# A gated cross-attention and LoRA-FFN block on eight cores: bundled loads, fp32 queries for the first two tiles, whole-tile transposes of the maxima, half-height masks and a new order of calls

## The chip, the cores and the metric

One Trainium2 chip, eight cores. Each core works on two of the sixteen batches, without talking to the others. The metric is the device time in microseconds of the slowest core; lower is better. Times inside an execution are counted from the start of its span.

## The reference, cut to what matters

Per batch there are 512 rows of x with 256 numbers, and 64 context rows. The block is a cross-attention with 16 heads of 16, then an FFN of 1024 whose hidden layer gets a rank-4 term of the expert that a gate picks per row. Both are added through a tanh gate.

```python
def xattn(q_in, ctx, mask, Wq, bq, Wk, bk, Wv, bv):
    q = split_heads(q_in @ Wq.T + bq)          # 16 heads of 16
    k = split_heads(ctx @ Wk.T + bk)
    v = split_heads(ctx @ Wv.T + bv)
    scores = einsum('bhqd,bhkd->bhqk', q * 0.25, k)
    scores = scores + ((1.0 - mask) * -10000.0)[:, None]
    return einsum('bhqk,bhkd->bhqd', softmax(scores), v)

def ffn(x, gate_W, gate_b, wi_W, wi_b, wo_W, wo_b, lora_A, lora_B):
    top1 = argmax(softmax(x @ gate_W.T + gate_b))
    base = x @ wi_W.T + wi_b
    for i in range(8):
        lora = (x @ lora_A[i].T) @ lora_B[i].T
        out += (top1 == i) * (relu(base + lora) @ wo_W.T + wo_b)

x = x + tanh(g_xattn) * xattn(layernorm(x), ctx, mask, ...)
x = x + tanh(g_ffn) * ffn(layernorm(x), ...)
```

## The kernel before, in words

A core's 1024 rows are four tiles u = 0..3 of 256 rows (two subtiles of 128); tiles 0 and 1 are the first batch, 2 and 3 the second. SBUF and PSUM are laid out by hand, and so is the order of work: each engine's block defines small functions and then lists their calls. Engines meet only through semaphores (a call waits at its head, an instruction counts up at its end), and each engine works its list strictly in order. That list is what sets the order of the work.

Precision is kept by splitting fp32 values into a high part in fp32r and the rest, so that a product is three fp32r matmuls (high by high, high by low, low by high). The split of a PSUM result is a copy by ScalarE (high) followed by a subtraction by VectorE (low), `split_x`, `split_queries`, `split_x1`, `hiddens`.

A tile's attention: statistics on VectorE (`statistics_x`, L1024), the inverse root on GpSimd (`rstd_x`, L375), normalising on ScalarE (L499), transposes on TensorE (`turn_x`, L640), split, `queries` (L649, twelve matmuls of 256 columns), split, `scores_for_max` (L664: for each subtile two mask matmuls of 512 columns, L685, and four score matmuls, L690), maxima on VectorE (L1044, four reductions), transposes of the maxima (`turn_max`, L695, per subtile four fp32 matmuls that each write a strip of 32 partitions, L701), then the scores again, keys by queries (`score_bias` L704, `scores` L713, `less_maxima` L725), exponentials on ScalarE (L522), `values` (L737), `context_out` on ScalarE (L527), `turn_context` (L752), and on VectorE `attended` (L1054: reciprocal, product, residual sum) and the statistics of x1. The mask term is built by ScalarE and VectorE from 64 rows: the high part in rows 0:64 of bT, the low part in rows 64:128 (L469, L986); tiles 0 and 1 use all 128 rows in L685, tiles 2 and 3 two halves of 64.

A tile's FFN: `turn_x1` (L761), split, `gate` (L768), `routing` on VectorE (L1078), `turn_lowrank` (L783), eight hidden tiles of 128 (`hidden_base`, six matmuls each, L806 to L808; `hidden_lowrank`, one, L816), `hiddens` on ScalarE and VectorE, `output` (L825, for each of two subtiles 24 matmuls, L834 to L836), and on VectorE the final sum (L1117), which SyncE stores.

PSUM is two sets of four banks; ATT and FFN say which set a tile's stage takes, and `set_free` makes a stage wait for the one before it in that bank. TensorE's list interleaves tiles: attention of 0 and 1, FFN of 0 with attention of 2, FFN of 1 with attention of 3, FFN of 2 and 3. Ahead of everything it runs seven matmuls on ones (`keep_warm`, L602) while the first loads are under way. Weights need preparing: wq, wi and wo split by ScalarE and VectorE or GpSimd, and `weight_sums` (TensorE L626, ScalarE L480) column sums of wi that go into three rows of the low-rank weight; `gate` of tile 0 waits for them.

All loads come from SyncE's queue in this order: x 0, the packed small constants, x 1, the key bundle (context and Wk), x 2, wq, wv, wo_b and bv (each one row, broadcast to 128 partitions), mask 0 and 1, wi 0 and 1, x 3, the low-rank weight (102 rows), wo.

Of the kernel before, what the change touches and what calls it, by code (L numbers as in the profile page):

```python
# [51 lines left out]
PACK = C_GB + E  # L52

# [12 lines left out]
def build(nc, x, kbundle, maskT, wqT, pack, wvT, bv, wiT, woT, lowT, wo_b, y):  # L66
    with ExitStack() as ctx:
# [6 lines left out]
        def sem(name):  # L74
            return ctx.enter_context(nc.semaphore(name))

        kb_raw = sb("kb_raw", [P, KT * NB * SK + KT * D])
        ctx_raw = kb_raw[:, 0:KT * NB * SK].rearrange("p (k n) -> p k n", k=KT)
        wk_raw = kb_raw[:, KT * NB * SK:].rearrange("p (k n) -> p k n", k=KT)
        wq_raw, wv_raw = sb("wq_raw", [P, KT, D]), sb("wv_raw", [P, KT, D])  # L80
        packed = sb("packed", [P, PACK])
# [3 lines left out]
        bv_b, wob_b = sb("bv_b", [P, D]), sb("wob_b", [P, D])  # L85
        wi_raw, wo_raw = sb("wi_raw", [P, KT, F]), sb("wo_raw", [P, FT, D])
        lb_raw = sb("lb_raw", [P, F])
        bt, bm = sb("bt", [SK, U * T]), sb("bm", [SK, U * T])
# [7 lines left out]
        bT, bT2 = sb("bT", [P, U * T], F32R), sb("bT2", [P, U * T], F32R)  # L96
# [16 lines left out]
        xn = sb("xn", [P, NT, D])  # L113
# [3 lines left out]
        nm, mr = sb("nm", [P, U, NT, PR]), sb("mr", [P, 2, T], F32R)  # L117
# [7 lines left out]
        ve1, ri1, me1, sh1, ve2, ri2, rt = (sb(n, [P, U, NT]) for n in ("ve1", "ri1", "me1", "sh1", "ve2", "ri2", "rt"))  # L125
# [9 lines left out]
        k_in, q_in, pack_in, v_in, bv_in, lb_in, wo_in, wob_in = (  # L135
            sem(n) for n in ("k_in", "q_in", "pack_in", "v_in", "bv_in", "lb_in", "wo_in", "wob_in"))
# [6 lines left out]
        bt_done, bT_hi, bT_done, bT_again = sem("bt_done"), sem("bT_hi"), sem("bT_done"), sem("bT_again")  # L143
        tanh_done, bv_done, bq_done, wob_done = (sem(n) for n in ("tanh_done", "bv_done", "bq_done", "wob_done"))
# [6 lines left out]
        stat1, aggr1, var1 = Events(sem("stat1"), NT), Events(sem("aggr1"), NT), Events(sem("var1"), 2)  # L151
        rstd1, shift1 = Events(sem("rstd1")), Events(sem("shift1"))
        xn_done = Events(sem("xn_done"), NT)
        xT_full, xh_done, xl_done = Events(sem("xT_full")), Events(sem("xh_done")), Events(sem("xl_done"))
# [3 lines left out]
        mT_full, mT_done = Events(sem("mT_full")), Events(sem("mT_done"))  # L158
        sT_full, pT_done = Events(sem("sT_full"), PT), Events(sem("pT_done"), PT)
        pv_full, cT_done = Events(sem("pv_full"), 2), Events(sem("cT_done"), 2)  # L160
        c_full, rs_done, on_done, x1_done = (Events(sem(n)) for n in ("c_full", "rs_done", "on_done", "x1_done"))
# [6 lines left out]
        gate_full, gate_hi, gate_read = Events(sem("gate_full")), Events(sem("gate_hi"), NT), Events(sem("gate_read"))  # L168
# [3 lines left out]
        h_full, hh_done, hl_done = (Events(sem(n), FB) for n in ("h_full", "hh_done", "hl_done"))  # L172
        o_full, o_read = (Events(sem(n), NT) for n in ("o_full", "o_read"))
# [11 lines left out]
        def turned_ps(u):  # L185
            return banks[ATT[u]][0]

        def q_ps(u):
            return banks[ATT[u]][1]

        def smax_ps(u, i):
            return banks[ATT[u]][(2, 3, 0, 1)[i]]

        def nmT_ps(u):
            return banks[ATT[u]][2]
# [39 lines left out]
        k_ps = [banks[1][2][:, 0:NB * SK], banks[1][3][:, 0:NB * SK]]  # L235
        v_ps = banks[1][1][:, 0:D]
        g_ps = banks[0][2][:, 0:GW]
# [12 lines left out]
        def _(sp):  # L250
# [9 lines left out]

            def load_pack():
                sp.dma_start(packed[:, :], pack).then_inc(pack_in, DMA)
# [53 lines left out]
        def _(pool):  # L316
# [85 lines left out]
            def output_scale(a):  # L402
                if a == 0:
                    pool.wait_ge(tanh_done, 1)
# [820 lines left out]
```

## Time and profile before

| | us |
|---|---|
| median of three runs (116.88, 116.88, 118.47) | 116.88 |
| span of the profiled execution, slowest core (core 7) | 114.6 |
| spans of the eight cores | 111.8 to 114.6 |
| TensorE busy on core 7 | 102.2 |
| VectorE, ScalarE, GpSimd busy | 65.4, 47.6, 35.4 |

The page profiles one execution. Its own device time is not listed apart from the three runs; beside the median of 116.88 its span of 114.6 leaves 2.3 us for what lies around the span. A TensorE record of a fp32 or fp32r matmul lasts longer than its distance to the next, since matmuls overlap: the distance between starts is what a matmul costs.

### The profile page before, as it was taken

The page shows a single profiled execution, that of the slowest core. Times are in us where ns is not written, and L with a number is a line of the kernel's source. Part 1 is how long each engine was busy: PE and PEld are TensorE (multiplying, and loading weights), DVE is VectorE, ACT ScalarE, POOL GpSimd, SP SyncE. Part 2 cuts the span into 40 slices and gives each one's busy share as a digit, 9 for nine tenths or more (in the row PEclk, how much of TensorE's full clock was granted, in tenths as well). Part 3 has the DMA queues.
Part 4 walks back from the last instruction along what each step waited for, and adds up shares of the span by engine and source line. Part 5 has one row for each costly group of instructions (what it writes and reads, how often), then busy time and mean ns, then how long its engine had stood idle before and what let it go on. Part 6 is the DMA issues. An engine that isn't in the chain of part 4 may idle for free.

```text
span 114.6 us, 2494 instructions; the slowest of 8 cores (111.8 to 114.6 us)
## 1 busy us (share of the span) xinstructions
PE 102.2 (89%) x991; PEld 90.0 (79%) x991; DVE 65.4 (57%) x180; ACT 47.6 (42%) x90; POOL 35.4 (31%) x90
## 2 busy tenths in 40 slices
PE   4826979999695796999999999999999999999990
PEld 4615866677353795897979999988989999999990
DVE  3336679995089893874038864960818755407211
ACT  4143978418955953245730345053440720124200
POOL 6637502898207924904000060050000640000000
PEclk9995589999999869999999999999999999999999
DMA  2886799730000000000010100000101000101011
GB/s 72 133 274 159 198 344 277 179 137 3 6 0 0 3 0 0 6 0 0 6 46 0 46 0 6 0 0 0 49 3 46 0 6 3 46 0 46 6 46 46
DMA packets 3304, 6.27 MB, mean 55 GB/s; under 512 B 502, under 2 KB 1782, under 8 KB 3164
## 3 DMA queue, kind: packets, MB, share of 16 engines
q1 hardware_dynamic: 3292, 6.10, 19.0%
q8 instruction: 8, 0.13, 0.5%
q14 instruction: 4, 0.03, 0.1%
HBM read 5.05 MB, written 1.05 MB: 53 GB/s over the span
## 4 chain that ended last, share of the span: by engine, by line
PE 78%; DMA 9%; ACT 4%; SPq 3%; DVE 2%; issue 2%; DVEq 0%; ACTq 0%
DMA bv_b<-bv 9%; PE ps L834 7%; PE ps L806 7%; PE ps L807 7%; PE ps L808 7%; PE ps L836 7%; PE ps L835 7%; PE ps L710 4%; PE ps L816 4%; PE ps L685 4%; PE ps L758 4%; PE ps L722 3%; PE ps L747 3%; PE ps L690 2%; PE ps L637 2%; PE ps L701 2%
## 5 line engine op out<-in xcount | busy, mean ns | idle before, releaser
L806 PE MATMUL ps<-x1h,wi 128*128 128x256 f32 x64 | 19.2, 300 | 0.0
L834 PE MATMUL ps<-wo,hh 128*128 128x256 f32 x64 | 18.8, 293 | 0.0
L807 PE MATMUL ps<-x1l,wi 128*128 128x256 f32 x64 | 18.7, 292 | 0.0
L808 PE MATMUL ps<-x1h,wi 128*128 128x256 f32 x64 | 18.5, 290 | 0.0
L836 PE MATMUL ps<-wo,hl 128*128 128x256 f32 x64 | 18.0, 281 | 0.0
L835 PE MATMUL ps<-wo,hh 128*128 128x256 f32 x64 | 17.9, 280 | 0.0
L543 ACT ACTIVATE hh<-ps 128x512 fp32r<-128x512 f32 x16 | 9.5, 599 | 13.4 <-PE ps L816 13.3
L1117 DVE SCALAR_TENSOR_TENSOR x<-ps,rt,x 128x256 f32<-128x256 f32 x8 | 3.9, 483 | 18.1 <-PE ps L836 18.1
L1110 DVE SCALAR_TENSOR_TENSOR hl<-ps,hh 128x512 fp32r<-128x512 f32 x16 | 10.8, 686 | 4.9 <-ACT hh L543 4.9
L806 PEld LDWEIGHTS ps<-x1h,wi 128*128 128x128 f32 x64 | 12.8, 200 | 0.1
L808 PEld LDWEIGHTS ps<-x1h,wi 128*128 128x128 f32 x64 | 12.8, 201 | 0.0
L807 PEld LDWEIGHTS ps<-x1l,wi 128*128 128x128 f32 x64 | 12.8, 200 | 0.0
L834 PEld LDWEIGHTS ps<-wo,hh 128*128 128x128 f32 x64 | 12.1, 188 | 0.7 <-issue 0.4
L835 PEld LDWEIGHTS ps<-wo,hh 128*128 128x128 f32 x64 | 12.1, 189 | 0.0
L836 PEld LDWEIGHTS ps<-wo,hl 128*128 128x128 f32 x64 | 12.0, 188 | 0.0
L525 ACT ACTIVATE pT<-ps 128x512 f32<-128x512 f32 x16 | 8.5, 604 | 5.5 <-PE ps L732 5.5
L1050 DVE TENSOR_REDUCE nm<-ps 128x8 f32<-128x512 f32 x16 | 10.1, 683 | 0.8 <-PE ps L690 0.7
L386 POOL TENSOR_SCALAR ve<-mv 128x2 f32<-128x2 f32 x4 | 0.9, 222 | 30.8 <-DVE mv L1071 30.8
L413 POOL TENSOR_TENSOR x<-x,wob_b 128x256 f32<-128x256 f32 x8 | 5.7, 735 | 10.6 <-PE ps L637 10.6
L816 PE MATMUL ps<-ucT,loraB 102*128 102x256 f32 x32 | 8.5, 292 | 0.0
L530 ACT ACTIVATE cT<-ps 128x512 f32<-128x512 f32 x8 | 4.4, 602 | 6.3 <-PE ps L747 6.3
L637 PE MATMUL ps<-ident,xn 128*128 128x128 f32 x16 | 3.2, 335 | 3.6 <-ACT xn L503 3.6
(136 smaller groups left out, 222.3 us busy)
## 6 DMA issues: line engine op xcount, KB each, us to landing
xt<-x SPq DMA_DIRECT2D x4, 256.0 KB, 6.1
wi_raw<-wiT SPq DMA_DIRECT2D x2, 512.0 KB, 10.4
wo_raw<-woT SPq DMA_DIRECT2D x1, 1024.0 KB, 15.7
y<-x SPq DMA_DIRECT2D x8, 128.0 KB, 1.7
lb_raw<-lowT SPq DMA_DIRECT2D x1, 408.0 KB
kb_raw<-kbundle SPq DMA_DIRECT2D x1, 384.0 KB, 6.3
wq_raw<-wqT SPq DMA_DIRECT2D x1, 256.0 KB, 6.8
wv_raw<-wvT SPq DMA_DIRECT2D x1, 256.0 KB, 7.0
```

Source lines behind the costliest of these rows:

```text
L413: pool.tensor_tensor(x1[:, f, t, :], x1[:, f, t, :], wob_b[:, :], ALU.add).then_inc(x1b_done.sem, 1)
L525: act.activation(pT[:, a % 2, i, :, :], pairs_of(score_ps(a, i)), ACT.Exp).then_inc(pT_done.sem, 1)
L543: act.activation(hh[:, 2 * i:2 * i + 2, :], pairs_of(hidden_bank(f, i)), ACT.Relu).then_inc(hh_done.sem, 1)
L806: pe.matmul(out, wi[:, 0, k, c], x1h[:, f % 2, k, :], start=k == 0, stop=False)
L807: pe.matmul(out, wi[:, 0, k, c], x1l[:, f % 2, k, :], start=False, stop=False)
L808: pe.matmul(out, wi[:, 1, k, c], x1h[:, f % 2, k, :], start=False, stop=False)
L816: last = pe.matmul(hidden_ps(f, i), loraB[0:LK, i * P:(i + 1) * P], ucT[0:LK, f % 2, :], start=False, stop=True)
L834: pe.matmul(o, hh[:, i, c], wo[:, i, 0, :], start=i == 0, stop=False)
L835: pe.matmul(o, hh[:, i, c], wo[:, i, 1, :], start=False, stop=False)
L836: last = pe.matmul(o, hl[:, i, c], wo[:, i, 0, :], start=False, stop=i == FT - 1)
L1050: dve.tensor_reduce(nm[:, u, t, 0:H].rearrange("p (g a h) -> p a g h", g=KT, a=2)[:, a, :, :], smax_ps(u, i)[:, :].rearrange("p (g h k) -> ...
L1110: dve.scalar_tensor_tensor(hl[:, 2 * i:2 * i + 2, :], pairs_of(hidden_bank(f, i)), 0.0, hh[:, 2 * i:2 * i + 2, :].bitcast(F32), ALU.max, A ...
```

## The change

It is a change of many small parts, with a reordering of nearly every list of calls.

Loads: the packed constants ride in the key bundle, bv in the wv bundle, wo_b in the wo bundle (all already spread to 128 rows in HBM), masks are loaded as 128 rows (the 64 twice). The queue is x 0, keys, x 1, values, wq, mask 0, wi 0, x 2, x 3, low-rank, output weights, mask 1, wi 1.

Queries of tiles 0 and 1 are fp32 matmuls on raw weights, from an unsplit copy xf of the turned x (left half by ScalarE, right half by VectorE); turned x and queries of these tiles get a bank for each half. The factor 0.25 moves from wq to the head masks of the keys. x of tiles 0 and 1 is normalised by VectorE, of 2 and 3 by GpSimd, with one tensor_scalar from mean and inverse root; the shift is gone.

Maxima are written into 128 columns laid out so that one fp32 transpose per subtile does what four strip matmuls did. The masks of the maxima come in halves of 64 rows from a separate tile bh for all tiles. Values: the two halves of heads are made by separate matmuls (8 of 128 columns for 2 of 256), so that VectorE writes them by one instruction. A PSUM bank of two hidden tiles is opened once (start only on the first of two). ScalarE's hiddens wait for the outputs of the tile before. bias_low, values_bias, queries_weight_low go to GpSimd, TensorE's weight sums are read by VectorE.

```diff
-            load_x(0)
-            load_pack()
-            load_x(1)
-            load_keys()
-            load_x(2)
-            load_query_weights()
-            load_value_weights()
-            load_output_bias()
-            load_value_bias()
-            load_mask(0)
-            load_mask(1)
-            load_wi(0)
-            load_wi(1)
-            load_x(3)
-            load_lowrank()
-            load_output_weights()
+            load_x(0)
+            load_keys()
+            load_x(1)
+            load_value_weights()
+            load_query_weights()
+            load_mask(0)
+            load_wi(0)
+            load_x(2)
+            load_x(3)
+            load_lowrank()
+            load_output_weights()
+            load_mask(1)
+            load_wi(1)
...
+            def queries_whole(n):
+                pe.wait_ge(q_in, DMA)
...
+                xf_left.wait(pe, n)
+                xf_right.wait(pe, n)
+                for g in range(KT):
+                    for k in range(KT):
+                        last = pe.matmul(q_ps(n, g), wq_raw[:, k, g * P:(g + 1) * P], xf[:, n, k, :], start=k == 0, stop=k == KT - 1)
+                    last.then_inc(q_full.sem, 1)
...
-                        r = slice(0, P) if u < PARTS else slice(a * SK, (a + 1) * SK)
-                        mask = bT2 if u >= PARTS and a == 1 else bT
+                        r = slice(a * SK, (a + 1) * SK)
...
-                    for i in range(PT):
-                        last = pe.matmul(nmT_ps(a)[i * PR:(i + 1) * PR, t * P:(t + 1) * P], nm[:, a, t, :], ident[:, :], start=True, stop=True)
+                    last = pe.transpose(nmT_ps(a)[:, t * P:(t + 1) * P], nm[:, a, t, :], ident[:, :])
...
-                        pe.matmul(out, wi[:, 0, k, c], x1h[:, f % 2, k, :], start=k == 0, stop=False)
+                        pe.matmul(out, wi[:, 0, k, c], x1h[:, f % 2, k, :], start=k == 0 and i % 2 == 0, stop=False)
```

TensorE's list, old and new, up to the first hidden layer:

```diff
-            keep_warm(0, 0, 7)
-            gate_means()
-            turn_x(0)
-            keys(0)
-            keys(1)
-            turn_x(1)
-            batch_values()
-            queries(0)
-            queries(1)
-            scores_for_max(0, 0, 1)
-            scores_for_max(1, 0, 1)
+            keep_warm(1, 0, 1)
...
+            keys(0)
+            keys(1)
+            gate_means()
+            turn_x(0)
+            batch_values()
+            queries_whole(0)
+            keep_warm(1, 0, 1)
+            turn_x(1)
+            scores_for_max(0, 0)
+            queries_whole(1)
+            scores_for_max(0, 1)
+            scores_for_max(1, 0, 1)
...
-            values(0)
-            turn_context(0)
-            values(1)
-            turn_x(2)
-            turn_context(1)
-            turn_x1(0)
-            weight_sums()
-            gate(0, 0, 1)
-            hidden_base(0, 0, 2, 4)
-            queries(2)
-            turn_lowrank(0)
+            values(0, 0, 1)
+            weight_sums()
+            turn_context(0, 0, 1)
+            values(1, 0, 1)
+            turn_x(2)
+            turn_x1(0)
+            turn_context(1, 0, 1)
+            gate(0, 0)
+            hidden_base(0, 4, 5, 0)
+            gate(0, 1)
+            hidden_base(0, 1)
+            queries(2)
+            hidden_base(0, 2, 3)
+            turn_lowrank(0)
```

GpSimd's list of that stretch is now `rstd_x(0)`, `rstd_x(1)`, `keys_high(0)`, `values_bias()`, `keys_low(0)`, `keys_high(1)`, `bias_low(0)`, `rstd_x(2)`, `normalize_x(2)`, `rstd_x(3)`, `keys_low(1)`, `wi_low(0)`, `wi_low(1)`, `scale_x1(0)`, `output_scale(0)`, `queries_weight_low()`, `normalize_x(3)`, `scale_x1(1)`, `mean_columns(0)`, `bias_low(1)`, `mean_columns(1)`, `output_bias(0, 0)`, `wo_low(0, 2, 4, 6)`. ScalarE runs `context_out(0)`, `wi_high(1)`, `context_out(1)` there, and `wi_high(0)` before the queries of tile 1. On VectorE the order at the start is `maxima(0, 0, 1)`, `split_queries(0, 1)`, `split_queries(1, 0, 1)`, `maxima(0, 2, 3)`, `maxima(1, ...)`. In the FFN stretches the lists are interleaved more finely (outputs of both subtiles, hidden tiles in another order), with the same number of matmuls.

## Rows read from the trace of the kernel before

**Rows 1.** The page: busy time, and TensorE's line of the 40 slices
```profile
PE 102.2 (89%) x991; PEld 90.0 (79%) x991; DVE 65.4 (57%) x180; ACT 47.6 (42%) x90; POOL 35.4 (31%) x90
PE   4826979999695796999999999999999999999990
```
**Rows 2.** TensorE of core 7 by stretch: us, busy (instructions), granted clock, DMA
```profile
37.90:44.00 6.10, 6.10 (x40) 0.72 0.00 0
44.00:46.00 2.00, 1.10 (x10) 1.00 0.00 0
...
105.00:112.00 7.00, 6.92 (x59) 1.00 0.06 21
```
**Rows 3.** The chain of work that ended last: start, us, what
```profile
4.88 9.87 DMA bv_b<-bv
...
16.79 0.39 PE ps L659
...
35.09 1.04 PE ps L632 x16
...
37.89 0.28 PE ps L778
...
40.24 0.21 PE ps L806
...
111.95 0.48 DVE x L1117
```
**Rows 4.** DMA of core 7 by stretch: us, granted clock, busy share, GB/s
```profile
4.00:6.00 2.00, 1.00 0.81 49
...
9.50:12.50 3.00, 0.50 0.48 96
12.50:20.00 7.50, 0.83 1.03 305
20.00:27.00 7.00, 1.00 0.49 133
```
**Rows 5.** TensorE in order of time, at the start
```profile
8.60 1.99 PE L609 MATMUL ps<-kb_raw 128*128 128x128 f32 x8
...
12.42 1.91 PE L616 MATMUL ps<-wv_raw,kb_raw 128*128 128x256 f32 x4
```
**Rows 6.** The chain again, in the attention
```profile
19.39 0.73 PE ps L685 x2
...
20.56 0.66 PE ps L685 x2
...
22.74 0.57 PE ps L701 x16
...
25.60 0.57 PE ps L701 x16
...
28.49 1.56 ACT pT L525 x3
...
34.66 0.44 PE ps L637 x4
...
71.30 0.43 PE ps L685 x2
...
71.96 0.23 PE ps L685 x2
```
**Rows 7.** VectorE in order of time: maxima of tiles 0 and 1, and `attended(0)`
```profile
20.89 4.27 DVE L1050 TENSOR_REDUCE nm<-ps 128x8 f32<-128x512 f32 x7
...
32.18 0.70 DVE L1059 TENSOR_TENSOR ps<-ps,rs 128x512 f32<-128x512 f32 x1
```
**Rows 8.** GpSimd in order of time
```profile
5.10 0.23 POOL L377 TENSOR_SCALAR ve<-mv 128x2 f32<-128x2 f32 x1 [0.27 <-DVE mv L1031]
...
23.86 2.53 POOL L368 TENSOR_TENSOR wi<-wi_raw,wi 128x512 fp32r<-128x512 f32 x2
26.48 0.48 POOL L377 TENSOR_SCALAR ve<-mv 128x2 f32<-128x2 f32 x1
```

More of the change, by code:

```diff
@@ L748, in values, with turn_context @@
                                              pT[r, a % 2, i, g, :], start=True, stop=True)
-                            if g == KT - 1 and i == PT - 1:
+                            if i == PT - 1:
                                 last.then_inc(pv_full.sem, 1)
-            def turn_context(a):
-                for h in range(2):
+            def turn_context(a, *halves):
+                for h in halves:
                     cT_done.wait(pe, a, h)
@@ L856, in _ @@
             less_maxima(0)
[L857 to L858 removed]
+            turn_max(1, 0, 1)
+            score_bias(1, 2, 3, 1, 0)
             scores(1, 0)
@@ L883, in _ @@
+            hidden_base(0, 6, 7)
+            hidden_lowrank(0, 3, 4, 5)
+            score_bias(2, 3)
+            hidden_lowrank(0, 6)
+            turn_max(2, 0)
+            output(0, 0, 0)
+            hidden_lowrank(0, 7)
+            output(0, 0, 1)
+            turn_max(2, 1)
+            score_bias(2, 0)
+            output(0, 1, 0)
+            score_bias(2, 1, 2)
             turn_x1(1)
-            score_bias(2, 1, 2)
+            scores(2, 1)
             scores(2, 0)
-            scores(2, 1)
@@ L887, in _ @@
             less_maxima(2)
-            output(0, 0, 0, 1, 2, 3)
-            gate(1, 0)
-            output(0, 0, 4, 5, 6, 7)
-            values(2)
-            gate(1, 1)
-            output(0, 1, 0, 1, 2, 3, 4, 5, 6, 7)
-            turn_context(2)
-            turn_lowrank(1)
-            turn_x(3)
-            hidden_base(1, 0, 2, 4)
-            hidden_lowrank(1, 0)
-            hidden(1, 1)
-            hidden_lowrank(1, 2)
-            hidden(1, 3)
-            queries(3)
-            hidden_lowrank(1, 4)
@@ L904, in _ @@
-            hidden(1, 5, 6)
-            scores_for_max(3, 0, 1)
-            hidden(1, 7)
-            output(1, 0, 0, 1)
-            turn_x1(2)
-            output(1, 0, 2, 3, 4, 5)
-            turn_max(3)
-            score_bias(3, 3, 0, 1)
+            output(0, 1, 1, 2, 3)
+            output(0, 0, 2, 3, 4)
+            gate(1, 0, 1)
+            values(2, 0, 1)
+            output(0, 1, 4, 5)
+            output(0, 0, 5)
+            output(0, 1, 6)
+            turn_x(3)
+            turn_context(2, 0, 1)
@@ L912, in _ @@
+            output(1, 1, 0, 1)
+            output(1, 0, 3)
+            output(1, 1, 2)
+            score_bias(3, 0)
+            turn_max(3, 0)
+            score_bias(3, 1, 3)
+            turn_max(3, 1)
+            output(1, 0, 4)
+            output(1, 1, 3, 4)
+            score_bias(3, 2)
             gate(2, 0)
-            score_bias(3, 2)
             scores(3, 0)
```

678 lines of the change are left out of this document (359 added, 319 removed).

## The prediction

> **What bounds the kernel now.** I read the page first, then TensorE by stretches, then the chain of waits. The page shows TensorE 89% busy and its slices at 9 from the middle to the end, while the other engines are between a third and a bit over half [rows 1]. From 46 us on there is no hole in it, and in 105 to 112 it is 6.92 of 7.00 [rows 2]. The chain says the same: after 37.89 it hardly leaves TensorE until the last sum on VectorE at 111.95 [rows 3]. So the end is the moment at which the first gate starts (37.89), plus the TensorE work behind it, plus the tail. Time can come from three places: TensorE work that goes, holes before 46, and the low clock.
>
> The holes are told by the same rows. The chain starts with the broadcast of bv, issued at 4.88 and landed 9.87 later; it holds the values, and they hold the queries of tile 1 at 16.79 [rows 3]. Between 16.79 and 37.89 the last hole is the weight sums: their matmuls at 35.09 take 1.04 and the gate starts only at 37.89, ScalarE's four copies in between [rows 3]. A hole of 0.90 lies in 44 to 46, and in 37.9 to 44 the granted clock is 0.72 on average: after the holes of the attention it fell to the lower of its two levels, 1.2 GHz, and a matmul there costs 0.21 instead of 0.12 [rows 2, 3]. Some 17 matmuls were hit, 1.5 us.
>
> So of 111.95 - 37.89 = 74.1 us, 1.5 are clock and 0.9 hole: **71.7 us** of work at the full clock stand behind the first gate. The tail, from the end of TensorE at 111.9 to the span's end of 114.6, is 2.7 and stays: last sum and last store are the same. I call the new start of the first gate S; the rest is a sum.
>
> **Loads.** Two stretches move almost nothing: 49 GB/s in 4 to 6 and 96 in 9.5 to 12.5, against 305 in 12.5 to 20 [rows 4]. The second holds the two broadcasts, 256 KB in rows of 1 KB that here take about 2.5 us more than their bytes at 305. They go. The first follows the pack (rows of 376 bytes) but also the first packets of the key bundle; it may stay. The key bundle, whose landing starts the keys at 8.60 [rows 5], is now 431 KB behind x 0 and lands at 5.9 without that dip and at 7.9 with it; I take 7.0. The page "DMA: Bandwidth & Descriptors" of the Trainium skill (Rules for kernel authors, Why small descriptors are slow) speaks for the bundles: small rows cost more than their bytes. By it the first dip would go with the pack, and the sum would be 1.1 us lower; this is the case of the early start below.
>
> **Start on TensorE.** Eight warm matmuls end near 5, keys start at 7.0. Keys took 1.99 [rows 5], to 9.0; gate means 0.6 to 9.6; turn_x(0) 1.0 to 10.6 (x is normalised by about 6.9, so it no longer waits for that); values 1.91 [rows 5] to 12.5, as eight matmuls of half the columns whose two halves write other strips. fp32 queries: four matmuls of 256 columns, eight records. Two such matmuls, four records, took 1.91 at the start [rows 5]; in the weight sums 16 records on four strips side by side took 1.04, so four in a strip the same 1.04 at full clock [rows 3]. So a query tile costs 2.1 (full clock) to 3.8 (start), against twelve at 0.12, 1.4, before. I take 2.6 for tile 0, to 15.1, and 2.1 for tile 1. It pays with the cover that goes: no split of x or wq in front, no wait for bv. Then a warm matmul, turn_x(1), the first maxima scores at 16.0 to 16.6, queries of tile 1 to 18.7, the other three subtiles to about 20.7.
>
> The masks by halves cut a subtile of maxima scores from 1.17 (19.39 to 20.56) to 0.66 (71.30 to 71.96) or less [rows 6]: 2 us over four. It buys nothing directly, as VectorE then is late: seven maxima took 4.27 [rows 7], 0.61 each. From 16.7 VectorE has eight maxima (4.9), four query splits (1.5) and a hole of 0.3 to 0.5: done at 23.4, against 25.2 (20.89 + 4.27) [rows 7].
>
> **Attention.** From turn_max(0) to turn_max(1) took 2.86 (22.74 to 25.60), sixteen records of 0.57 among it; a transpose of this size costs 0.11 (four in 0.44) [rows 6], so two cost 0.22, and 2.86 becomes 2.5. turn_max(1) at 23.5, plus 2.5 for the scores, less 0.1, ends at 25.9, where before it was 28.5. The fp32 cost, the gains of the masks and of the transposes are thus all seen through VectorE's 23.4.
>
> ScalarE then sets the pace: seven exponentials after the first at 0.52 (three in 1.56) [rows 6] and one copy of the maxima end at 27.9. values(0) from 25.9 to 27.0; weight_sums fill 27.0 to 28.0, where TensorE would be waiting; context of tile 0 copied by 28.9, turned by 29.5; values(1) to 30.6; turn_x(2) to 31.0. VectorE reads the weight sums at 28.0 to 29.5, while it has nothing else. `attended(0)`: 0.36 + 0.70 + 0.69 (the middle one [rows 7]) and gaps give x1 at 31.4; turn_x1(0) to 31.9, copy to 32.5, subtraction after the statistics to 33.2. S = 33.4 against 37.89. ScalarE's wi_high(1) lies in a wait for values(1) and costs 0; without that cover it would cost 1.0.
>
> wi 1 now comes last. The stretch 20 to 27 has a DMA share of 0.49 [rows 4]: few engines do the end. That end is the low-rank load and wo, 1.43 MB in 7 us. They start some 2.3 us earlier for 704 KB less ahead of them, and up to 2.5 more for the broadcasts; with mask 1 and wi 1 they are 2.33 MB, of which the 102-row load keeps its size, so 10 to 11 us. That gives wi 1 at 25 to 29, against 27.0 wanted. I add 0.3.
>
> **Between the first gate and the dense part.** Four hidden tiles more and queries(2) cover the routing: 0.45 + 2.1 + 0.45 + 0.7 + 1.4 + 1.4 = 6.5, to 39.9. VectorE needs after 33.2 the second attended, statistics, split_x(2), routing and choice, 6.2 us, to 39.4. GpSimd: wi_high(1) at 29.9, two at 1.27 [rows 8] to 32.5, scale_x1 1.1, queries_weight_low 1.3, normalize_x(3) 1.5, scale_x1(1) 1.1, mean_columns(0) 0.7: 38.2. All three fit by 0.5 to 1.7, so the hole of 0.90 goes as well, and with shorter holes the clock should stay high.
>
> **Work behind S.** Two turn_max at 0.35 less: -0.7. Hidden and output matmuls keep their number; the single start flag costs 0, between -0.2 and 0.2. normalize_x, bias_low, values_bias and queries_weight_low on GpSimd are 0 as long as the slack above stands; an unseen tensor_scalar of 256 to 512 columns there lies between 0.23 (two columns) and 1.27 (512) [rows 8]; I take 0.75 for 256 columns and 1.2 for 512, by the latter. The copies xf cost 0.4 on each engine, in place of 0.6 and 0.65. For the finer interleaving and tight waits I add 1.4, from between 0 (nothing after 46 now [rows 2]) and 5 (0.9, the hole of today, at each of some five hand-overs).
>
> **Sum.** 33.4 + 0.3 + 71.7 - 0.7 + 1.4 + 2.7 = 108.8; with 2.3 around the span, **111.1**. The clock hit core 7 late and others not; I expect it not to, and take off 0.4 for that the slowest core was in part slowest by it. Forecast **110.7 us**, 6.2 under the median.
>
> **Rivals.**
> *Early start.* The first dip goes too and the clock is high by the queries: keys at 5.9 and 0.5 a tile less for queries; 0.5 to 1 less of the 1.4. That gives 108.2. For it: the pack is gone. Against: the key bundle's own first packets stand in the dip.
>
> *Start not won.* The dips keep their length for another cause, queries take 3.8 and 3: S = 36, **113.3**. For it: the start clock, 0.5 in 9.5 to 12.5 [rows 4].
>
> *GpSimd becomes the bound.* Its slack before turn_lowrank(0) is 1.7 us. Beside VectorE's two-input work a two-column operation took 0.48, not 0.23 [rows 8]. If its eight longer operations there stretch by 0.5 each, the slack is gone and 2.5 are late: 113.5; more behind, at wo_low, 114.5. The page "SBUF — State Buffer" of the Trainium skill (SBUF: two separate sides) has a rule for this: VectorE and GpSimd share a port pair that one of them locks for a whole instruction. The 0.48 agrees.
>
> *Slower: the last load decides.* weight_sums stands in TensorE's list ahead of turn_context(0), so everything waits for wi 1. From its landing the path to S is 6.5 us. If the 2.33 MB go at the 133 GB/s of 20 to 27 [rows 4], they end 17.5 after some 18 (20 less the 2.3), wi 1 lands at 35.5 and S is 42.0: **119.4**. It decides from 27.0, and reaches today's time at 33.2. Against it: in 12.5 to 20 the rate was 305, and the low share comes with the 102-row load, whose bytes do not grow.
>
> **How the numbers follow.** Forecast 0.55, early start 0.15, start not won 0.15, GpSimd 0.10, last load 0.05. The forecast's own range is 109 to 112.5. Leaving out the last load and the ends of the others, the range is 107.8 to 114.2. About 2% (2.3 us) can be told from no change: below 114.5 is faster. Faster: the first three and half of GpSimd less the top of start not won, 0.86; same 0.09; slower 0.05.
>
> **What would show it.** Right: no L685 of 128 rows; first gate near 33.5; maxima of tile 1 done near 23.4; 4 to 6 us later no low clock; TensorE without a hole from there; DMA without a dip at 9.5. Wrong: a gate start after 36, a wait of weight_sums for wi_raw, ucT's transposes waiting for GpSimd's uc, or holes over 2 us in sum after 40.

## The result, and the profile after

The changed kernel took **111.67 us** (median of four runs, 111.22 to 112.11), beside it the kernel before 117.19 (116.88 to 118.47). The ratio is 0.9495, with a 95% interval of 0.941 to 0.9579: 5% faster. The forecast was 110.7, with a range of 107.8 to 114.2. On a second chip the changed kernel's ratio was 0.9599 (0.9543 to 0.9655). The ratios leave out executions in which a group of four cores ran slow as a whole, or that took over 1.5% more than the fastest of the same kernel, and the medians do not, so a ratio can differ a little from the quotient of two medians.

The page after, of core 6, the slowest of its execution: busy times, and the slices of TensorE, GpSimd, its granted clock and the DMA.

```profile
span 110.0 us, 2457 instructions; the slowest of 8 cores (107.9 to 110.0 us)
PE 98.1 (89%) x941; PEld 87.0 (79%) x941; DVE 64.0 (58%) x182; ACT 42.5 (39%) x79; POOL 45.9 (42%) x89
...
PE   4968559999877998959999999999999999999990
...
POOL 6732299106999999985910000820000830000000
PEclk9999985999999999999999999999999999999999
DMA  2999999410000000000000200000110000000112
...
PE 54%; POOL 26%; issue 10%; DMA 5%; DVE 2%; SPq 1%; POOLq 0%
```

TensorE lost 4.1 us of busy time and still fills 89% of a shorter span [rows 1]. Two lines are new. GpSimd went from 35.4 to 45.9 us and has a run of nines from the eleventh of the 40 slices to the seventeenth (27.5 to 46.8 us); and the chain that ended last, which hardly left TensorE behind 37.89 [rows 3], is GpSimd for a quarter of the span.

The DMA of core 6 by stretch, with the columns of [rows 4] behind the busy times of the engines:

```profile
4.00:6.00 2.00, 2.00 (x11) 1.55 (x10) 0.76 (x5) 0.35 (x2) 1.63 (x8) 1.00 1.07 184
...
9.50:12.50 3.00, 2.89 (x19) 2.19 (x15) 0.99 (x5) 1.22 (x2) 0.09 (x1) 1.00 1.02 279
12.50:20.00 7.50, 4.98 (x20) 3.54 (x20) 3.93 (x10) 3.89 (x9) 6.41 (x6) 0.77 0.98 272
20.00:27.00 7.00, 6.83 (x98) 4.96 (x104) 6.44 (x20) 2.83 (x7) 1.36 (x2) 1.00 0.16 65
```

Beside core 7 of the kernel before both dips are gone: 184 where 49 GB/s stood, 279 where 96 stood, and from 20 on little is left (65). Over all eight cores the second dip was real before (66 to 127 GB/s in 9.5 to 12.5, now 220 to 299). The first was there on four cores only (49 to 83 in 4 to 6, against 150 to 202 on the other four); now it is 122 to 216. TensorE of core 6 in order of time:

```profile
5.08 1.27 PE L620 MATMUL ps<-kb_raw 128*128 128x128 f32 x8
...
9.73 1.99 PE L675 MATMUL ps<-xf,wq_raw 128*128 128x256 f32 x8
...
14.35 0.50 PE L704 MATMUL ps<-both,bh 64*128 64x512 f32 x2 [1.95 <-POOL km L370]
...
15.76 3.65 PE L675 MATMUL ps<-xf,wq_raw 128*128 128x256 f32 x8 [0.67 <-DVE xf L1062]
...
35.21 0.28 PE L794 MATMUL ps<-gA,x1h 128*128 128x80 f32 x1 [0.66 <-issue]
...
47.97 0.39 PE L845 MATMUL ps<-wo,hh 128*128 128x256 f32 x1 [1.16 <-POOL wo L389]
```

The keys start at 5.08 where 8.60 stood [rows 5], 3.5 us early. Four cores start them at 5.03 to 5.34 and the other four at 6.51 to 6.84; before, all started them between 8.26 and 9.23. The first maxima scores (L704) then wait 1.95 us for GpSimd's masked keys. In the stretch behind that wait the granted clock is 0.77, so part of it ran at 1.2 GHz: the fp32 queries of tile 1 take 3.65. On core 0, whose wait was 1.01, they took 1.97; on core 5 the wait was 2.12 and the clock stayed at 1.00 all the same. The gate starts at 35.21 on core 6 and at 31.57 to 34.05 on the others. VectorE's last sum starts 72.1 us behind it on cores 2, 4, 5, 6 and 7, but about 74.0 on cores 0, 1 and 3.

In the kernel before the same stretch took 72.5 us on five cores, and 74.0 to 74.1 on cores 0, 1 and 7, whose clock fell behind the gate. So it hardly shrank. What the change won lies ahead of the gate, which came at 37.6 in the mean of the eight cores and now comes at 33.3.

What adds the two us on cores 0, 1 and 3 begins in GpSimd's list, here that of core 6:

```profile
25.53 0.72 POOL L393 TENSOR_TENSOR ri<-ve,half 128x2 f32<-128x2 f32 x1 [5.90 <-DVE ve L1051]
26.36 2.46 POOL L399 TENSOR_SCALAR xn<-xt,mv,ri 128x256 f32<-128x256 f32 x2
...
30.04 4.97 POOL L384 TENSOR_TENSOR wi<-wi_raw,wi 128x512 fp32r<-128x512 f32 x4
...
36.50 1.30 POOL L366 TENSOR_TENSOR wq<-wq_raw,wq 128x512 fp32r<-128x512 f32 x1
37.78 2.44 POOL L399 TENSOR_SCALAR xn<-xt,mv,ri 128x256 f32<-128x256 f32 x2
...
42.14 1.93 POOL L359 TENSOR_SCALAR bm<-bt 64x512 f32<-64x512 f32 x1
```

It idles for 5.90 us until VectorE has the statistics of tile 2 and has no gap to speak of until 49. `normalize_x` costs 1.23 us for 256 columns (2.46 for two), the mask of 512 columns 1.93. A core whose gate comes early meets this queue. Core 3, TensorE, then GpSimd and VectorE at the same moment:

```profile
31.57 0.28 PE L794 MATMUL ps<-gA,x1h 128*128 128x80 f32 x1 [0.66 <-issue]
...
40.55 0.33 PE L802 MATMUL ps<-identr,uc 128*128 128x128 f32 x2 [1.79 <-POOL uc L418]
```
```profile
38.76 0.32 POOL L416 CAST uc<-mv 128x4 fp32r<-128x4 f32 x2
39.16 1.25 POOL L418 TENSOR_TENSOR uc<-mv,uc 128x4 fp32r<-128x4 f32 x1
```
```profile
39.07 1.27 DVE L1032 SCALAR_TENSOR_TENSOR loraB<-lbh,lows,lb_raw 102x1024 fp32r<-102x1024 f32 x1
```

A subtraction of four columns takes 1.25 us, against 0.20 at 41.85 on core 6. It started behind VectorE's operation on 1024 columns with two inputs in SBUF and ended with it, and TensorE waits 1.79 for it. So about 1.05 of the wait is the meeting of these two operations. It is seen on cores 0, 1 and 3 and on no other; the others wait 0.22 to 0.33 there. Behind the wait the clock of cores 1 and 3 fell to its lower level. Core 3 by stretch, from the gate into the wait, and behind it:

```profile
31.57:40.20 8.63, 6.91 (x56) 6.62 (x56) 7.54 (x24) 2.82 (x5) 8.14 (x14) 1.00 0.00 1
42.40:45.80 3.40, 3.40 (x18) 3.40 (x17) 2.44 (x5) 0.78 (x2) 3.24 (x7) 0.50 0.02 5
```

On core 3 the 74.1 us hold 2.1 of waits, where core 6 has 1.65 in its 72.1; the other 1.6 is the clock's. Core 0 kept its clock and waited another 1.45 for wo.

### The profile page after: what moved, and what is told of

Same layout as the page of the kernel before. It is cut to its first block, busy times and chain, and to the rows that moved or that the text cites. A ratio compares the mean times of both kernels' runs of the same rounds, so it can differ in the third digit from the quotient of the medians.

```text
span 110.0 us, 2457 instructions; the slowest of 8 cores (107.9 to 110.0 us)
## 1 busy us (share of the span) xinstructions
PE 98.1 (89%) x941; PEld 87.0 (79%) x941; DVE 64.0 (58%) x182; ACT 42.5 (39%) x79; POOL 45.9 (42%) x89
## 3 DMA queue, kind: packets, MB, share of 16 engines
HBM read 5.25 MB, written 1.05 MB: 57 GB/s over the span
## 4 chain that ended last, share of the span: by engine, by line
PE 54%; POOL 26%; issue 10%; DMA 5%; DVE 2%; SPq 1%; POOLq 0%
PE ps L845 8%; PE ps L846 7%; PE ps L847 7%; PE ps L821 6%; DMA xt<-x 5%; PE ps L823 5%; PE ps L822 5%; POOL wi L384 4%; POOL xn L399 4%; POOL bm L359 4%; PE ps L830 3%; POOL bT L362 2%; POOL ri L393 2%; PE ps L764 2%; POOL km L370 2%
## 5 line engine op out<-in xcount | busy, mean ns | idle before, releaser
L845 PE MATMUL ps<-wo,hh 128*128 128x256 f32 x64 | 18.7, 293 | 1.2 <-POOL wo L389 1.2
L821 PE MATMUL ps<-x1h,wi 128*128 128x256 f32 x64 | 18.5, 289 | 0.0
L823 PE MATMUL ps<-x1h,wi 128*128 128x256 f32 x64 | 17.9, 279 | 0.0
L822 PE MATMUL ps<-x1l,wi 128*128 128x256 f32 x64 | 17.9, 279 | 0.0
L845 PEld LDWEIGHTS ps<-wo,hh 128*128 128x128 f32 x64 | 12.0, 188 | 2.2 <-POOL wo L389 1.4
L821 PEld LDWEIGHTS ps<-x1h,wi 128*128 128x128 f32 x64 | 12.0, 188 | 0.5 <-issue 0.4
L822 PEld LDWEIGHTS ps<-x1l,wi 128*128 128x128 f32 x64 | 12.1, 189 | 0.0
L823 PEld LDWEIGHTS ps<-x1h,wi 128*128 128x128 f32 x64 | 12.0, 188 | 0.0
L430 POOL TENSOR_TENSOR x<-x,ob_raw 128x256 f32<-128x256 f32 x8 | 5.8, 733 | 13.4 <-PE ps L652 13.4
L1077 DVE SCALAR_TENSOR_TENSOR ql<-ps,kb_raw,qh 128x256 fp32r<-128x256 f32 x8 | 3.7, 481 | 5.5 <-ACT qh L529 5.4
L830 PE MATMUL ps<-ucT,loraB 102*128 102x256 f32 x32 | 6.6, 288 | 0.2 <-DVE loraB L1032 0.2
```

Of the source, the lines that this page charges most:

```text
L430: pool.tensor_tensor(x1[:, f, t, :], x1[:, f, t, :], wob_b[:, :], ALU.add).then_inc(x1b_done.sem, 1)
L821: pe.matmul(out, wi[:, 0, k, c], x1h[:, f % 2, k, :], start=k == 0 and i % 2 == 0, stop=False)
L822: pe.matmul(out, wi[:, 0, k, c], x1l[:, f % 2, k, :], start=False, stop=False)
L823: pe.matmul(out, wi[:, 1, k, c], x1h[:, f % 2, k, :], start=False, stop=False)
L830: last = pe.matmul(hidden_ps(f, i), loraB[0:LK, i * P:(i + 1) * P], ucT[0:LK, f % 2, :], start=False, stop=i % 2 == 1)
L845: pe.matmul(o, hh[:, i, c], wo[:, i, 0, :], start=i == 0, stop=False)
```

## The experiments

Each ratio is to the kernel before, run on the same chip. "The wide sums" are `weight_sums`.

**The loads alone, in the kernel before.** Bundles and the new order of loads; calls and arithmetic stay.

```diff
-            load_pack()
-            load_x(1)
             load_keys()
-            load_x(2)
+            load_x(1)
             load_query_weights()
             load_value_weights()
-            load_output_bias()
-            load_value_bias()
+            load_x(2)
             load_mask(0)
```

> The kernel before with the new loads alone: constants, bv and wo_b bundled, keys second, no broadcast; list of calls and all arithmetic as before. If the loads are what won the start, queries of tile 1 start near 15.0 instead of 16.79 and the time falls by 1.5 to 2.5 us, to about 115 us. Rival: the holes behind 28 us and the order are the whole gain; then the time falls by under 0.7 us. In both, the waits of the gate for the weight sums (1.8 us) stay.

Measured 118.49 us beside 118.82, ratio 0.999 (0.9943 to 1.0037). Nothing, as the rival had it, though the dip is gone. Its core 6, DMA by stretch, then TensorE, then VectorE:

```profile
9.50:12.50 3.00, 0.99 (x5) 0.70 (x5) 1.24 (x6) 1.34 (x4) 1.38 (x4) 0.50 1.05 265
```
```profile
17.78 0.38 PE L650 MATMUL ps<-xh,wq 128*128 128x256 f32 x1 [1.14 <-DVE vv L1012]
...
38.87 0.28 PE L769 MATMUL ps<-gA,x1h 128*128 128x80 f32 x1 [1.79 <-ACT lb_raw L475]
```
```profile
11.98 0.75 DVE L1018 BATCH_NORM_STATS2 st<-xt 128x6 f32<-128x256 f32 x2 [1.69 <-DMA xt<-x]
...
16.23 1.49 DVE L1012 SCALAR_TENSOR_TENSOR vv<-ps,kb_raw,vb_raw 64x128 f32<-64x128 f32 x4
```

VectorE's list, in its old order, waits for x 2, which now comes later, and the values stand behind it. The queries of tile 1 come at 17.78 where the last hole ended at 16.79 [rows 3]. The low clock of this stretch (0.50) is not the reason: core 0, at 1.00 until 41, has them at 18.40 behind a wait of 1.57 for the same values. A transfer made early is worth what the lists behind it do with it.

**The broadcasts put back, in the changed kernel.** Two extra loads of 128 KB, each one row to 128 partitions, ahead of mask 0; nobody reads them.

```diff
+            load_broadcast(0)
+            load_broadcast(1)
             load_mask(0)
```

> The kernel after with two broadcast loads of 128 KB put back as extra transfers ahead of mask 0; nothing reads them. If the broadcasts are what made the dip of 3 us, mask 0 lands some 2.5 us later than 11.2, the first scores for the maxima start near 16 instead of 14.35, and the time rises by 1.5 to 2.5 us, to about 113.7. Rival: the dip had another cause and 256 KB cost their bytes only, 0.8 us or less, which the wait for the keys hides: no change.

Measured 115.77 beside 118.82, ratio 0.9764 (0.9693 to 0.9836), where the changed kernel has 0.9495 and 0.9599: about half of the gain is gone. Its core 0, DMA, then TensorE:

```profile
9.50:12.50 3.00, 2.33 (x13) 1.82 (x11) 0.62 (x2) 0.00 (x0) 0.00 (x0) 1.00 0.81 115
```
```profile
16.96 0.80 PE L711 MATMUL ps<-both,bh 64*128 64x512 f32 x2 [5.13 <-POOL km L377]
```

The dip is back (115 GB/s here and 115 to 214 over the eight cores, 284 and 220 to 299 without the broadcasts). ScalarE starts on mask 0 at 13.87, where core 6 of the changed kernel does at 11.25, and its list holds the second half of the keys behind the mask. So the broadcasts made the second dip, and in the new order the cost lands on the masked keys.

**Keys ahead of the mask on ScalarE.**

```diff
             keys_high(0)
+            keys_high(1)
             bias_high(0, early_cols)
             bias_both(0, early_cols)
-            keys_high(1)
```

> The kernel after with ScalarE's second half of the keys ahead of the two mask conversions. If the hole of 2.0 us ahead of the first scores for the maxima comes from ScalarE standing at the mask's landing with the keys behind it, km is made near 9.5 and that hole shrinks to 0.5 to 1.2 us; the time falls by 0.6 to 1.2 us. Rival: GpSimd's chain from 25.5 us on sets the end whatever the start does: no change.

Measured 112.16 beside 118.82, ratio 0.9406 (0.9338 to 0.9473). The wait for `km` is gone, but the same scores now wait for the high part of the queries, on core 5:

```profile
13.25 0.50 PE L704 MATMUL ps<-both,bh 64*128 64x512 f32 x2 [1.11 <-ACT qh L529]
```

Half of the hole is left, since the queries still stand behind the two mask conversions. The waits on GpSimd at 41 stay. The ratio lies within the interval of the changed kernel's 0.9495 and below its 0.9599; the changed kernel did not run on this chip, so the times cannot tell the two apart.

**wi's rest 0 into GpSimd's idle time.**

```diff
             bias_low(0, early_cols)
+            wi_low(0, 0, 1)
             rstd_x(2)
...
-            wi_low(0, 0, 1)
             wi_low(1, 0, 1)
```

> The kernel after with the low part of wi's first half moved into GpSimd's idle stretch at 19.6 to 25.5, ahead of the inverse root of tile 2. If GpSimd bounds 30 to 48 us, its chain there gets 2.5 us shorter, the waits of the transposes of uc (up to 1.8) and of the first output for wo (1.2 to 1.4) go, and the time falls by 1.2 to 2 us, to about 110. Rival: TensorE's own start of the first gate sets the end, as I predicted, and the waits only move: a fall under 0.5 us.

Measured 111.67 beside 118.82, ratio 0.9376 (0.932 to 0.9431). Now all eight cores need 71.4 us from gate to last sum, not 72.1 to 74.1: the wait of L802 is gone and that of L845 is 0.7. The gate did not come earlier (31.99 to 36.00), but core 1, with its gate at 31.99 as early as core 3's before, has no wait there, and no core has a low clock behind the gate. So GpSimd's queue, with what followed from it, cost 0.7 us behind the gate on five cores and 2.6 on three. In the time it is less plain: the ratio is 1.2 to 2.2 points below those of the changed kernel, which did not run on this chip, and the forecast of 1.2 to 2 us fits that.

**The wide sums late, as before the change.**

```diff
             turn_context(1, 0, 1)
+            weight_sums()
             gate(0, 0)
```

> The kernel after with the weight sums behind the transposes of tile 1's context again, as before the change; VectorE still reads them. If S, the start of the first gate, sets the end, S moves from 33 to 35.5 or later (1.07 for the matmuls, 1.8 for the four reads, less 0.5 for the wait that goes) and the time rises by 1.5 to 2.5 us. Rival: GpSimd's chain, ready at 35 with wi and at 42 with uc, hides most of it: a rise under 0.7 us.

Measured 112.59 beside 118.82, ratio 0.9475 (0.9415 to 0.9534). On this chip the changed kernel has 0.9599 (0.9543 to 0.9655), so the time fell, against the theory and against the rival. Core 2, whose clock stayed at 1.00:

```profile
26.25 1.15 PE L773 MATMUL ps<-ident,cT 128*128 128x128 f32 x8 [1.61 <-ACT cT L544]
...
33.86 0.28 PE L793 MATMUL ps<-gA,x1h 128*128 128x80 f32 x1 [2.02 <-DVE lb_raw L1067]
```

The gate waits 2.02 us for the sums, and the cover of 1.6 that they had filled is a hole. Yet only 71.6 us lie behind it on this core: a gate that comes late no longer meets GpSimd's queue. Over the eight cores the gate comes at 35.8 in the mean, 2.2 us later than in the changed kernel on this chip, with 71.4 to 72.1 behind it for 72.1 to 74.6. By these traces 1.3 us of the step's 2.2 are lost again behind the gate. That the version is even faster they do not explain: the two profiled executions took 113.83 and, for the changed kernel, 113.34.

**Twelve rounded matmuls for tiles 0 and 1 instead of four in fp32.** x and wq are split at once, and wq's rest is computed by VectorE, so GpSimd loses 1.3 us of its queue too. Run twice, together with **the same move of wq's rest alone** in the changed kernel:

```diff
-                        last = pe.matmul(q_ps(n, g), wq_raw[:, k, g * P:(g + 1) * P], xf[:, n, k, :], start=k == 0, stop=k == KT - 1)
+                        pe.matmul(q_ps(n, g), wq[:, 0, k, c], xh[:, n % 2, k, :], start=k == 0, stop=False)
+                        pe.matmul(q_ps(n, g), wq[:, 0, k, c], xl[:, n % 2, k, :], start=False, stop=False)
+                        last = pe.matmul(q_ps(n, g), wq[:, 1, k, c], xh[:, n % 2, k, :], start=False, stop=k == KT - 1)
```

The move alone, first GpSimd's list, then VectorE's:

```diff
             output_scale(0)
-            queries_weight_low()
...
             statistics_x(3)
+            queries_weight_low()
             weight_sums()
```

> The kernel after with the queries of tiles 0 and 1 as twelve fp32r matmuls of split x and split wq, as before the change, the split of wq by ScalarE and VectorE ahead of them. TensorE alone gets 0.25 us per tile cheaper (1.65 for eight fp32 records, 1.4 for twelve). If the fp32 queries pay by the cover that goes (splits of x and wq ahead of them), the queries of tile 0 start at 11 to 12 instead of 9.7, and the time rises by 0.5 to 2 us against the kernel after. Rival: the mask and the keys decide the start of the maxima anyway (first scores at 14.35), and the change is within 0.5 us.

> The kernel with twelve rounded matmuls a half for tiles 0 and 1 once more, beside the one that moves only the query weights' rest from GpSimd to VectorE. If the fp32 form is neutral, both come out within 0.7% of each other; if the fp32 form is what costs, this one is faster by 1% or more; if the two extra operations on VectorE and ScalarE at the start cost, this one is slower, by up to 1 us.

> The changed kernel with one subtraction moved: the rounding rest of the query weights (128x512, 1.30 us on GpSimd) is computed by VectorE in the idle time ahead of the sums of the wide gate weights (0.7 us there); tiles 0 and 1 keep their four fp32 matmuls a half. Theory, that GpSimd is the bound from 25.5 to 48 us: each microsecond taken from it there comes off the end, so the wait of L802 on uc falls from 1.8 to about 0.5, the end comes 0.5 to 1.2 us earlier and the time is 110.6 to 111.6 where the change gave 111.7 (ratio 0.940 to 0.952 to the kernel before), equal to the kernel with twelve rounded matmuls for both tiles that has the same subtraction moved. Rival, that the fp32 form itself costs a microsecond at the start: this kernel stays at the time of the change, and the one with rounded matmuls is faster than it by 1% or more.

Measured first: 112.36 beside 118.82, ratio 0.9477 (0.9439 to 0.9515), faster than the changed kernel on that chip (0.9599), against the theory. On the second chip it gave 112.07 beside 117.5, ratio 0.9542 (0.9496 to 0.9589), and the move alone **111.06**, ratio 0.9414 (0.9329 to 0.9498). So what had been won was GpSimd's relief; the rounded form costs about 1% (the two intervals just touch). Core 3 of the two shows where, first rounded, then fp32:

```profile
11.59 0.39 PE L676 MATMUL ps<-xh,wq 128*128 128x256 f32 x1 [2.46 <-DVE wq L1040]
```
```profile
9.25 1.99 PE L674 MATMUL ps<-xf,wq_raw 128*128 128x256 f32 x8
...
32.36 0.28 PE L793 MATMUL ps<-gA,x1h 128*128 128x80 f32 x1 [0.66 <-issue]
```

The rounded queries wait 2.46 us for wq's rest, and the gate is at 34.05 where the other has 32.36. The clock has its part in this: behind the wait core 3 ran at the lower level from 12.2 to 15.7. On cores 1, 4 and 7 of the rounded version, which waited 1.69 to 2.02 us and kept 1.00, the gate is at 32.4. At the start the clock fell on five cores with the rounded form and on three with the fp32 form. In the move alone all cores need 71.4 to 71.8 behind the gate.

**Three versions meant to be fast.** The first: on ScalarE keys_high(1) and the queries of tile 0 ahead of the masks; wi's rest 0 early on GpSimd; tile 3 normalised by VectorE. The changed kernel again, beside it on that chip, is the comparison.

```diff
             keys_high(0)
-            bias_high(0, early_cols)
-            bias_both(0, early_cols)
             keys_high(1)
             split_queries(0, 0, 1)
+            bias_both(0, early_cols)
             left_x(1)
+            bias_high(0, early_cols)
```

> The kernel after with four moves: ScalarE makes both key halves and tile 0's queries before it stands at the mask; wi's first low part in GpSimd's idle stretch; tile 3 normalised by VectorE (0.73 us there, 2.44 on GpSimd). Work behind S is 71.4 with no wait for GpSimd, and S itself 1 to 1.4 earlier where the keys' mask hole was. Theory: 1.5 to 3 us below the kernel after, a ratio near 0.93. Rival: S is set by the loads of each core and the clock at the start, and only the waits for wo and uc go: 0.5 to 1 us below.

> The kernel after, unchanged, beside the others of this call on one chip: a ratio near 0.95 to the kernel before.

Measured 110.25 beside 118.82, ratio 0.9288 (0.9223 to 0.9353), against 0.9599: 3.2% faster than the changed kernel. No wait on GpSimd is left behind the gate. What is left, on core 0, is TensorE's wait for VectorE, and beside VectorE's operation GpSimd's:

```profile
42.29 0.76 PE L829 MATMUL ps<-ucT,loraB 102*128 102x256 f32 x3 [1.24 <-DVE loraB L1031]
```
```profile
40.07 2.07 DVE L1031 SCALAR_TENSOR_TENSOR loraB<-lbh,lows,lb_raw 102x1024 fp32r<-102x1024 f32 x1
```
```profile
39.77 1.29 POOL L362 TENSOR_TENSOR bT<-bm,bh 64x512 fp32r<-64x512 f32 x1
41.02 1.30 POOL L416 CAST uc<-mv 128x4 fp32r<-128x4 f32 x2
```

The second adds wq's rest on VectorE and cuts that operation into two halves of 512 columns:

```diff
-                        pe.wait_ge(lb_done, 1)
+                        pe.wait_ge(lb_done, 1 + i // 4)
```

> The version with the early queries first on ScalarE, wi's rest 0 early on GpSimd and tile 3 normalised by VectorE, and on top of it the query weights' rest on VectorE (0.7 us in idle time) and the low-rank factor's rest in two halves of 512 columns, so that the first low-rank product of the hidden layer waits for half of it. Theory: the one wait that is left after 38 us (1.2 us at L829 on a VectorE operation of 2.0 us) falls to 0.3, so 0.8 us comes off: 109.4 where 110.25 was measured (ratio 0.922 to 0.93). Rival: the operation stretches beside GpSimd by the same share in halves, or the other work moves up against something else, and the time stays within 0.3 us of 110.25.

Measured 109.96 beside 117.5, ratio 0.9329 (0.9264 to 0.9394): no difference that the times can tell. The wait fell to 0.67, not to 0.3, and the two halves together still took 2.15. The third moves only GpSimd's `bias_low(1)` ahead of `scale_x1(1)`, so that none of its long operations lies beside VectorE's:

> The version before (early queries first on ScalarE, wi's rest 0 early, tile 3 normalised by VectorE, the query weights' rest on VectorE, the low-rank factor's rest in halves) with one call of GpSimd moved: the mask of tiles 2 and 3 (1.94 and 1.29 us) goes ahead of the statistics of tile 1, into 2.45 us in which GpSimd waits. The work stays the same; what changes is what GpSimd runs beside VectorE's low-rank factor. Theory, that two-input operations of the two engines exclude each other: the factor's two halves take 1.3 to 1.5 us in sum, not 2.16, GpSimd's small cast beside them 0.32, not 1.30, and the wait of L828 falls from 0.67 to 0.3 or less, unless the statistics of tile 1 come later by the 0.8 us that stick out. Rival, that the stretch is of VectorE's own making (the place in the list, the halves): the factor keeps 2.1 us and the wait 0.67. The time moves by 0.4 us at most, 109.4 to 110.0 where 109.96 was measured (ratio 0.929 to 0.934).

Measured **109.60** beside 118.28, ratio 0.9326 (0.926 to 0.9392). VectorE, then GpSimd of core 0:

```profile
38.28 1.40 DVE L1031 SCALAR_TENSOR_TENSOR loraB<-lbh,lows,lb_raw 102x512 fp32r<-102x512 f32 x2
```
```profile
38.25 0.82 POOL L416 CAST uc<-mv 128x4 fp32r<-128x4 f32 x2 [1.00 <-PE ps L800]
39.15 0.60 POOL L418 TENSOR_TENSOR uc<-mv,uc 128x4 fp32r<-128x4 f32 x1
```

The two halves take 1.40 now. GpSimd's two casts, which the theory had at 0.32, still took 0.82, and its four-column subtraction 0.60. TensorE has no wait of 0.2 us or more between the gate and 48, and from gate to last sum it is 70.4 us on all cores (71.1 in the second version, 71.3 in the first). So the stretch came from the other engine. The 0.7 us in the trace is not resolved by the times, which ran on two chips.

## Why the prediction was right, and where it was off

**Right.** The bound and the form of the sum: a gate start, the work behind it, the tail. The tail is 2.7 again (110.0 less 107.32). The forecast had 33.4 + 0.3, then 72.4 to the last sum; core 6 has 35.2 and 72.1. Around the span it took 2.3, where the profiled execution has 1.7 (111.68 less 110.0). The 71.7 us of work at the full clock holds: five cores of the kernel before kept the full clock behind the gate and had 72.5, with the hole of 0.90 in it. The transposes of the maxima (2.44 us from the last of tile 0 at 21.70 to the first of tile 1 at 24.14, against 2.5) and the keys' new place in the loads went as said. The rival of the last load fell: wi 1 had landed on all cores by 24.6, against 27.0 wanted. That the forecast is within 1 us of the time is in part luck, since the errors below cancel.

**Loads: too pessimistic.** The bundle was taken at 7.0 for the keys. They started at 5.03 to 6.84, 5.9 in the mean, the figure of the early start. The first dip went, though the key bundle's first packets stand in that stretch: with the pack four cores had 49 to 83 GB/s in 4 to 6, and in all versions without it no core had less than 91. No run moved the pack alone, so it fits as the cause and is not shown to be it. The Trainium skill's page "DMA: Bandwidth & Descriptors" (Rules for kernel authors, Why small descriptors are slow), which the prediction weighed and did not follow in the sum, was the better guide here: 184 GB/s where 49 stood.

**Start and attention: two errors that cancel.** "The first maxima scores at 16.0 to 16.6" came at 14.35 on core 6 and 13.06 on core 0, but behind waits of 1.95 and 1.01 for masked keys. The step had followed TensorE and VectorE and not ScalarE's list, where the second half of the keys stands behind two conversions of a mask that lands late. The fp32 queries were put at 2.6 and 2.1; eight starts cost 1.64 at full clock (9.73 to the next matmul at 11.37) and 3.65 behind the wait on core 6. The form as such pays: the rounded one is about 1% slower, by its wait for weights and the clock behind it.

From the first maxima scores to the gate the forecast has 16.8 to 17.4 us (33.4 less its 16.0 to 16.6). Seven cores took 18.7 to 19.2, and core 6, with the low clock, 20.9. Core 0:

```profile
13.06 0.50 PE L704 MATMUL ps<-both,bh 64*128 64x512 f32 x2 [1.01 <-POOL km L370]
...
26.53 1.15 PE L775 MATMUL ps<-ident,cT 128*128 128x128 f32 x8 [0.35 <-ACT cT L544]
28.15 1.10 PE L764 MATMUL ps<-pT,vv 64*32 64x256 f32 x32 [0.47 <-DVE lb_raw L1068]
...
32.24 0.28 PE L794 MATMUL ps<-gA,x1h 128*128 128x80 f32 x1 [0.66 <-issue]
```

The turning of a context took 1.15 where 0.6 was put. values(1) waits 0.47 for VectorE's four reads of the wide sums, which took 1.78 where 1.5 was put, and `attended(0)` stands behind the same reads. That the wide sums in ScalarE's cover bring the gate forward is shown by the run with them late; that they shorten the kernel is not.

**GpSimd: a mis-sized price, and a list not walked from its start.** "I take 0.75 for 256 columns and 1.2 for 512" measured 1.23 and 1.93. The forecast also lets wi's second rest begin at 29.9. On core 6 it began at 32.5: VectorE has the statistics of tile 2 behind all maxima (25.5), and then come the inverse roots, normalize_x(2) at 2.46 and wi's first rest at 2.5. `mean_columns(0)`, forecast for 38.2, was done there at 42.05 (start of 41.85 plus 0.20). Of these 3.8 us, 2.6 are the late start (1.0 of it the price of normalize_x(2)) and 0.9 the price of normalize_x(3). On core 3 wi's second rest began at 29.8, as forecast, and `mean_columns(0)` was done at 40.41: 0.9 late by normalize_x(3) and 1.05 by the meeting with VectorE. Its gate was 2.1 us ahead of the forecast's 33.7, so the slack of 0.5 to 1.7 was gone. The mask stands behind `mean_columns(0)`; its 0.7 falls on wo_low.

So the rival "GpSimd becomes the bound" was half true: 1.8 us on three cores, and at wo_low 1.00 to 1.45 on six, as that rival said. The move of wi's rest takes off the first and leaves 0.54 to 0.71 of the second, without touching TensorE's work. It shifts the list and the meeting with VectorE at once, so it does not part the two.

**Clock.** "The clock hit core 7 late and others not" overlooks cores 0 and 1 of the kernel before, whose clock fell behind the gate as well (74.0 us behind it, like core 7). That it would not fall there any more held for six cores; on cores 1 and 3 it fell again, behind the wait for uc.

**Work behind S.** The allowance of 1.4 for tight waits was met by other terms. The version with hardly a wait there needs 70.4, so the forecast's 71.0 without the allowance was 0.6 too high, and 72.1 holds 1.7 of waits.

**The port.** The prediction gave the mechanism as part of a rival with 0.48 against 0.23 as its only row, and put that row beside two-input work. It lies beside a tensor_scalar of VectorE with one input; the row beside the two-input one is the next, 0.64 against 0.22 elsewhere. Core 7 of the kernel before, VectorE and then GpSimd:

```profile
26.46 0.41 DVE L983 TENSOR_SCALAR bm<-bt 64x512 f32<-64x512 f32 x1
26.91 0.69 DVE L986 TENSOR_TENSOR bT<-bm,bT 64x512 fp32r<-64x512 f32 x1
```
```profile
27.04 0.64 POOL L378 TENSOR_SCALAR me<-mv 128x2 f32<-128x2 f32 x1
```

The runs show it plainly, in both directions: VectorE's 1.27 becomes 2.07 behind GpSimd's two-input operation, and GpSimd's 0.20 becomes 1.25 behind VectorE's. The Trainium skill's page "SBUF — State Buffer" (SBUF: two separate sides) says that the shared pair is an exclusive lock held for the whole instruction; the cases above agree within 0.2 us. GpSimd's tensor_scalar with one input does not, and there the measurement decides. In the move of wq's rest alone, core 3, the same VectorE operation began 0.9 us behind it and kept its 1.28:

```profile
38.54 1.93 POOL L359 TENSOR_SCALAR bm<-bt 64x512 f32<-64x512 f32 x1
```
```profile
39.44 1.28 DVE L1031 SCALAR_TENSOR_TENSOR loraB<-lbh,lows,lb_raw 102x1024 fp32r<-102x1024 f32 x1
```

On core 6 of the changed kernel it began 0.11 us behind the one at 42.14 and took 1.58:

```profile
42.25 1.58 DVE L1032 SCALAR_TENSOR_TENSOR loraB<-lbh,lows,lb_raw 102x1024 fp32r<-102x1024 f32 x1
```

If the 0.3 us above 1.28 is time in which it was held, it was let go 0.4 us into GpSimd's 1.93 (an estimate from these two rows).

**Open.** The masks in halves, the whole-tile transposes, the single start and the finer interleaving were not run by themselves. The gate starts spread over 31.6 to 35.2 in one execution. On core 6 the low clock has 1.7 us of that (20.9 for at most 19.2 elsewhere); how the rest divides between the landing of the key bundle and that of mask 0 was not taken apart. Why the clock fell behind a wait on one core and not behind the same wait on another is not shown either.

## What to carry to other kernels

When work is moved to an engine with slack, price each operation from a row of the same form on that engine, and then walk its whole list: its idle time may lie ahead of a late input, and its busy time just ahead of a consumer. When a load is made early, follow it through every list it passes, and look for the call that stands behind a later load. An operation of VectorE with two inputs in SBUF should not be placed beside GpSimd's work where either is waited for. Read the stretch behind a wait on every core: the wait can bring a low clock that costs as much again.

## What the runs showed of the hardware

- A tensor_scalar of GpSimd with two operations costs 1.23 us for 128x256 and 1.93 for 64x512 in fp32; a tensor_tensor of 128x512 costs 1.27.
- Four fp32 matmuls of 256 columns (eight starts) cost about 1.65 us at full clock and 3.6 at the lower level. Twelve fp32r ones cost 1.50 (11.20 to 12.70 on core 1 of the rounded version) and 2.73 (12.45 to 15.18 on core 0), but need both operands split.
- The broadcast loads lower the rate of the queue as a whole: 115 to 214 GB/s with them in 9.5 to 12.5, 220 to 299 in the changed kernel without them (in other executions without them single cores fell to 155).
- A four-column subtraction of GpSimd beside a two-input operation of VectorE took 1.25 us for 0.20. VectorE's operation of 1.28 took 2.07 when it began 0.30 us behind a GpSimd tensor_tensor, 1.58 when it began 0.11 behind a tensor_scalar with one input, and 1.28 when it began 0.9 behind one.
- Waits of 1.8 to 2.0 us of TensorE behind dense work were followed on some cores, and not on others, by a stretch at the lower level that cost about 1.6 us: in the kernel before behind the 1.79 ahead of the gate on three of eight cores, in the changed kernel behind the 1.79 for uc on two of three, with the wide sums late behind the 2.02 ahead of the gate on five of eight. In the three fast versions, whose waits behind the gate are 1.24 at most, it came on no core between gate and last sum.
